# Mixing phase: the next group's rows, norm and exponentials inside the current group; expert rows scattered on writing and loaded plainly

## The diff under test

The expert phase now scatters each tile's rows: GpSimd writes them by an indirect DMA to the place of their token (`expert_rows`, addressed by `slot_dest`), so that the next phase loads them with plain loads on SyncE's queue. The block number in the slot table is stored plus one, so that an empty slot can be told and given a place of its own. The constants of the mixing (`mix_fac`, `mix_keep`) are made in the expert phase, and its block ends with `no_gpsimd_drain=True`. In the mixing the exponentials and the products have two buffers, VectorE adds the next group's rows between the two halves of the current mixing and does that group's statistics and norm around the current group's addition, and ScalarE takes the next group's exponentials between two copies of the switch layer. GpSimd's products wait until the norm of the group before is written. The loops over groups are unrolled. The switch weights lie in memory of the expert weights. Cut to its core (`turn_y(i, k)` holds the transposes of one half of y, `stats_of` and `normalise` the two parts of the old `layer_norm`, `mix(i, k)` the old mixing of one half; the first `body` is TensorE's, the second ScalarE's):

```diff
-        slot_block, slot_token = sb("slot_block", P, TILES), sb("slot_token", P, TILES, dt=U32)
+        slot_block, slot_token, slot_dest = sb("slot_block", P, TILES), sb("slot_token", P, TILES, dt=U32), sb("slot_dest", P, TILES, dt=U32)
+        own, empty = sb("own", P, TILES), sb("empty", P, TILES)
...
-        block = ctx.enter_context(nc.Block())
+        block = ctx.enter_context(nc.Block(no_gpsimd_drain=True))
...
-            def store(t, b):
-                sp.wait_ge(y_ready, t + 2)
-                sp.dma_start(g.slot_out[bass.ds(t * P, P), :], y_tok[:, b, :]).then_inc(stored[b], 16)
...
+            sp.dma_start(time_decay[:], g.dram["time_decay"]).then_inc(time_loaded, 16)
+            sp.dma_start(time_first[:], g.dram["time_first"]).then_inc(time_loaded, 16)
...
                     load(m * 2 + (b + 3), 1 - b)
-                    store(m * 2 + b, b)
-            store(TILES - 3, 0)
-            store(TILES - 2, 1)
-            store(TILES - 1, 0)
...
-            for t in range(TILES + 1):
+            def fetch(t):
                 if t >= 2:
                     pool.wait_ge(xT_ps, t - 1)
                 p.indirect_dma_start(x_tok[:, t % 2, :], None, g.xm_rows,
                                      bass.IndirectOffsetOnAxis(ap=slot_token[:, t % TILES:t % TILES + 1], axis=0))\
                     .then_inc(x_loaded[t % 2], 16)
-                if 6 <= t < 6 + len(FOLDS):
-                    fold(t - 6)
+
+            def store(t):
+                pool.wait_ge(y_ready, t + 2)
+                p.indirect_dma_start(g.expert_rows, bass.IndirectOffsetOnAxis(ap=slot_dest[:, t:t + 1], axis=0),
+                                     y_tok[:, t % 2, :], None).then_inc(stored[t % 2], 16)
+            for t in range(4):
+                fetch(t)
+            pool.wait_ge(dest_ready, 1)
+            for t in range(TILES):
+                if t + 4 <= TILES:
+                    fetch(t + 4)
+                store(t)
+                if 4 <= t < 4 + len(FOLDS):
+                    fold(t - 4)
...
+            act.wait_ge(time_loaded, 32)
+            nc.scalar.activation(fac[:, 1, :], time_decay[:], ACT.Exp).then_inc(mix_const, 1)
...
+            link(v.tensor_scalar(slot_block[:], block_of, SEQS + 0.5, -float(SEQS), ALU.is_ge, ALU.mult))
+            link(v.scalar_tensor_tensor(out=slot_block[:], in0=block_of, scalar=-1.0, in1=slot_block[:],
+                                        op0=ALU.add, op1=ALU.add))
+            link(v.tensor_scalar(slot_block[:], slot_block[:], 0.0, float(P), ALU.max, ALU.mult))
+            link(v.tensor_tensor(slot_token[:], slot_block[:], row_of, ALU.add))
             dve.sem_inc(slots_ready, 1)
+            link(v.tensor_copy(slot_block[:], block_of))
+            link(v.tensor_scalar(own[:], tile_iota[:], float(P), row_number[:, 0:1], ALU.mult, ALU.add))
+            link(v.tensor_scalar(empty[:], slot_block[:], 0.5, None, ALU.is_lt))
+            link(v.tensor_scalar(own[:], own[:], -float((TILES - 1) * P), None, ALU.add))
+            link(v.tensor_scalar(slot_block[:], slot_block[:], float(P), float((TILES - 1) * P), ALU.mult, ALU.add))
+            link(v.tensor_tensor(own[:], own[:], empty[:], ALU.mult))
+            link(v.tensor_tensor(slot_block[:], slot_block[:], row_of, ALU.add))
+            link(v.tensor_tensor(slot_dest[:], slot_block[:], own[:], ALU.add))
+            dve.sem_inc(dest_ready, 1)
...
+        ek, ekv = ([sb(f"{x}{b}", P, KD, GROUP, SP1) for b in range(2)] for x in ("k_ek", "k_ekv"))
+        eu, euv = ([sb(f"{x}{b}", P, KD, GT) for b in range(2)] for x in ("k_eu", "k_euv"))
...
-        w1, w2 = sb("s_w1", P, KD, FF), sb("s_w2", P, KF, D)
+        w1 = g.moe_w2[:, 0].rearrange("p a b -> p (a b)").rearrange("p (k f) -> p k f", k=KD)
+        w2 = g.moe_w2[:, 1]
...
+        rows = g.expert_rows[TILES * P:, :].rearrange("(c q p) d -> p c q d", c=2, p=P)
...
+            def load_rows(i):
+                for h in range(2):
+                    for c in range(2):
+                        sp.dma_start(back[:, c, 2 * h:2 * h + 2, :], rows[:, c, bass.ds(i * GROUP + 2 * h, 2), :])\
+                            .then_inc(gathered[h], 16)
+            load_rows(0)
...
+                sp.wait_ge(moe_added, i * (2 * GROUP))
+                load_rows(i)
                 sp.wait_ge(v_used, i)
                 load_v(i)
...
-                        p.indirect_dma_start(back[:, c, j, :], None, g.slot_out,
-                                             bass.IndirectOffsetOnAxis(ap=g.dest_at[:, n:n + 1], axis=0)).then_inc(gathered, 16)
...
+                    pool.wait_ge(n2_ready, i * GROUP)
...
-                    gather(i + 1)
-                root(i * 2 + 2)
-                if more:
-                    root(i * 2 + 3)
+                    root(i * 2 + 2)
+                root(i * 2 + 3 if more else i * 2 + 2)
...
-            def body(i, ffn, more):
-                if ffn:
+            def body(i):
+                if i:
                     pe.wait_ge(nT_used, i * KD)
-                turn(n_tok, n_ready, i, kT_ps)
-                if ffn:
-                    up(i - 1)
-                for k in range(KD):
-                    pe.wait_ge(y_ready, i * KD + (k + 1))
-                    for j in range(GROUP):
-                        last = nc.tensor.transpose(bank_y[j // 2][:, j % 2, P * k:P * k + P],
-                                                   num[:, k, P * j:P * j + P], g.ident[:])
-                last.then_inc(y_ps, 1)
-                if ffn:
+                    up(i - 1, 0)
+                turn_y(i, 0)
+                if i:
+                    up(i - 1, 1)
+                turn_y(i, 1)
+                if i:
                     down(i - 1, 0)
+                if i + 1 < GROUPS:
+                    pe.wait_ge(nT_used, i * KD)
+                    turn(n_tok, n_ready, i + 1, kT_ps)
+                if i:
                     down(i - 1, 1)
-                pe.wait_ge(ek_ready, i * (2 * KD) + 2 * KD)
+                if i + 1 < GROUPS:
+                    pe.wait_ge(ek_ready, (i + 2) * (2 * KD))
                 turn(n2_tok, n2_ready, i, nT_ps)
-                if ffn:
+                if i:
                     down(i - 1, 2)
                     down(i - 1, 3)
                 else:
                     pe.wait_ge(r.loaded, r.loads)
-            bodies(pe, body)
+            turn(n_tok, n_ready, 0, kT_ps)
...
+            def body(i):
+                if i:
                     gelu(i - 1)
                     keep_out(i - 1, 0)
+                if i + 1 < GROUPS:
+                    exps(i + 1)
+                if i:
                     keep_out(i - 1, 1)
                 act.wait_ge(nT_ps, i + 1)
                 for k in range(KD):
-                    s.copy(g.xm_feat[:, k, bass.ds(i * GT, GT)], bank_t[k][:]).then_inc(nT_used, 1)
-                if ffn:
+                    s.copy(g.xm_feat[:, k, i * GT:i * GT + GT], bank_t[k][:]).then_inc(nT_used, 1)
+                if i:
                     keep_out(i - 1, 2)
                     keep_out(i - 1, 3)
-            bodies(act, body)
+            exps(0)
+            for i in range(GROUPS):
+                body(i)
...
-                dve.wait_ge(gathered, i * (16 * 2 * GROUP) + 16 * 2 * GROUP)
...
+                        if c == 0 and j % 2 == 0:
+                            dve.wait_ge(gathered[j // 2], i * 32 + 32)
...
+            def mix(i, k):
+                b = i % 2
+                dve.wait_ge(ek_ready, i * 4 + (2 * k + 1))
...
-            layer_norm(0, 0, n_tok, n_ready)
...
-                layer_norm(i, 1, n2_tok, n2_ready)
...
-                    layer_norm(i + 1, 0, n_tok, n_ready)
+            dve.wait_ge(moe_added, 2 * GROUP)
+            stats_of(0)
+            normalise(0, 1, n_tok, n_ready)
+            for i in range(GROUPS):
+                more = i + 1 < GROUPS
+                mix(i, 0)
                 if more:
                     add_moe(i + 1)
-                    layer_norm(i + 1, 0, n_tok, n_ready)
-                assert link.n == VEC_STEPS - (0 if more else VEC_NORM), link.n
-            bodies(dve, body)
+                mix(i, 1)
+                if more:
+                    dve.wait_ge(moe_added, (i + 2) * (2 * GROUP))
+                    stats_of(i + 1)
+                add_mixed(i)
+                if more:
+                    normalise(i + 1, 2 * i + 2, n_tok, n_ready)
+                    dve.wait_ge(n_ready, (i + 2) * GROUP)
+                stats_of(i)
+                normalise(i, 2 * i + 3 if more else 2 * i + 2, n2_tok, n2_ready)
+                dve.wait_ge(n2_ready, (i + 1) * GROUP)
...
+        g.expert_rows = nc.dram_tensor("expert_rows", ((TILES + BLOCKS) * P, D), F32, kind="Internal").ap()
```

(144 more changed lines are left out.)

35 lines of the change are left out of this document (1 added, 34 removed).

## What the kernel has to compute

```python
x = x + mamba_moe(layernorm(x), ...)       # its last part adds, for each token, prob1 * expert_a(token) + prob2 * expert_b(token)
x = x + wkv(time_decay, time_first, k=layernorm(x), v=ctx_2048)
x = x + switch_ffn(layernorm(x), ...)      # top 2 of 8 experts route the tokens, one set of weights, Gelu

# wkv, along the 128 tokens of a sequence, per feature (here without the running maximum):
#   den_t = sum over s < t of exp(-exp(time_decay) * (t - 1 - s)) * exp(k_s) + exp(time_first + k_t)
#   num_t = the same sum with exp(k_s) * v_s, plus exp(time_first + k_t) * v_t
#   y_t   = num_t / den_t
```

## Where the time went without the edit

| | |
|---|---|
| time, median of 3 runs | 1265.28 us (1263.7 to 1271.91) |
| the profiled execution: own time / span | 1267.5 us / 1265.8 us |
| TensorE busy | 1066.8 us (84%) |
| VectorE busy | 624.2 us (49%) |
| ScalarE / GpSimd busy | 378.4 us / 298.6 us |
| mean granted clock of TensorE | 0.913 |
| expert phase, first gather to last copy | 292.1 to 585.5 us |
| mixing and switch, to the router's products | 591.2 to 766.9 us |

### Profiler output for the unedited kernel

The page is one execution under the profiler, slowest core; times in us unless marked ns, Lnnn a source line. Parts: engine busy times, 40 slices in busy tenths (PEclk is TensorE's granted clock), DMA queues, the critical chain, the costliest instruction groups (busy, mean ns, idle before and its releaser), DMA issues. The chain is left out here.

```text
span 1265.8 us, 17799 instructions
## 1 busy us (share of the span) xinstructions
PE 1066.8 (84%) x6284; PEld 766.1 (61%) x6285; DVE 624.2 (49%) x1364; ACT 378.4 (30%) x801; POOL 298.6 (24%) x354
## 2 busy tenths in 40 slices
PE   3798998936999999994058989678999968799998
PEld 2355655635999999994036654455666735365565
DVE  4775757443222222222786771464756739534422
ACT  2645455211222222221032232264443233111110
POOL 3123233321222211112443320213435600000000
PEclk9898999967999999997569999787889978899999
DMA  6000000045554554553210100300000012000000
GB/s 221 1 1 18 1 17 1 18 183 191 172 200 167 183 190 166 193 179 126 78 39 20 50 1 1 140 4 1 2 2 2 3 67 67 0 14 3 17 17 17
DMA packets 30888, 87.62 MB, mean 69 GB/s; under 512 B 5361, under 2 KB 18674, under 8 KB 23794
## 3 DMA queue, kind: packets, MB, share of 16 engines
q1 hardware_dynamic: 27378, 77.47, 17.3%
q0 software_dynamic: 3456, 9.44, 2.2%
HBM read 76.54 MB, written 10.35 MB: 69 GB/s over the span
## 5 line engine op out<-in xcount | busy, mean ns | idle before, releaser
L1036 PEld LDWEIGHTS e_bank_u<-e_x_feat,e_w 128*128 128x128 f32 x1248 | 146.7, 193 | 4.3 <-issue 1.3
L1036 PE MATMUL e_bank_u<-e_x_feat,e_w 128*128 128x128 f32 x1248 | 147.2, 277 | 1.8 <-ACT e_x_feat L1060 1.8
L1047 PE MATMUL e_bank_o<-moe_w,e_h_feat 128*128 x624 | 141.2, 379 | 0.6 <-DVE e_y_tok L1139 0.6
L1047 PEld LDWEIGHTS e_bank_o<-moe_w,e_h_feat 128*128 128x128 f32 x624 | 115.5, 190 | 15.1 <-issue 1.0
L1131 DVE SCALAR_TENSOR_TENSOR e_h_feat<-e_tanh,e_bank_u 128x512 f32<-128x512 f32 x78 | 53.7, 688 | 127.8 <-ACT e_tanh L1068 127.8
L1068 ACT ACTIVATE e_tanh<-e_bank_u 128x512 f32<-128x512 f32 x78 | 46.6, 597 | 212.8 <-PE e_bank_u L1036 212.8
L996 POOL DMA_INDIRECT e_x_tok<-xm_rows,e_slot_token x40 | 38.3, 959 | 224.9 <-PE e_bank_x L1025 217.3
L1669 POOL TENSOR_TENSOR g_qbd<-g_q_feat,g_head 128x1024 f32<-128x1024 f32 x32 | 63.6, 1992 | 83.9 <-PE g_bank_s L1790 63.5
L311 PE MATMUL bank_a<-h_feat,win 128*128 128x512 f32 x144 | 70.8, 635 | 5.7 <-DVE gate L658 5.7
L1139 DVE COPY e_y_tok<-e_bank_o 128x256 f32<-128x256 f32 x39 | 16.6, 425 | 95.4 <-PE e_bank_o L1047 95.4
L2391 PE MATMUL f_bank_g<-f_n_feat,moe_w 128*128 128x512 f32 x128 | 62.0, 608 | 1.2 <-ACT f_n_feat L2411 1.2
(11 more groups left out here) (410 smaller groups left out, 1881.0 us busy)
## 6 DMA issues: line engine op xcount, KB each, us to landing
e_w<-in_moe_w SPq DMA_DIRECT2D x39, 1024.0 KB, 4.8
moe_w<-in_moe_w SPq DMA_DIRECT2D x8, 1024.0 KB, 8.9
slot_out<-e_y_tok SPq DMA_DIRECT2D x39, 128.0 KB, 1.9
xm_rows<-xm_tok SPq DMA_DIRECT2D x4, 512.0 KB, 3.0
k_v_feat<-in_ctx_feat SPq DMA_DIRECT2D x4, 512.0 KB, 4.3
s_w<-in_switch_w SPq DMA_DIRECT2D x2, 1024.0 KB
moe_w<-in_ffn_w SPq DMA_DIRECT2D x2, 1024.0 KB, 10.4
c_c_tok<-in_ctx SPq DMA_DIRECT2D x4, 512.0 KB, 4.0
```

The lines of the kernel that those rows point to most:

```text
L1036: last = nc.tensor.matmul(bank_u[b][n][:, f, :], w1[b][:, k, P * (HALF * n + f):P * (HALF * n + f + 1)], x_feat[:, b, k, :], start=(k == 0 ...
L1047: last = nc.tensor.matmul(bank_o[1 - b][:], h_feat[:, 1 - b, f, :], w2[:, bass.ds(e, 1), f, :].rearrange("p a d -> p (a d)"), start=(f == ...
```

## Forecast, written ahead of the run

TensorE's empty start, VectorE pacing the first group and TensorE nearly pacing later ones were taken as bounds; 1265.3 - 9.5 - 10.5 + 0.5 = 1245.8, stated as 1247 us for the switch weights, range 1237 to 1259.

## On the chip

The kernel now needs 1.5% less time.

The changed kernel takes 1252.32 us (median of 4 runs, 1250.78 to 1252.55) beside 1268.60 us (median of 4, 1263.70 to 1275.96) for the kernel before. The ratio is 0.9853, with a 95% interval of 0.9825 to 0.9881: 15 to 22 us less. The profiled execution took 1252.55 us with a span of 1250.5 us; the one before had 1265.8 us.

The account below looks back on a forecast made before the run.

Parts of the forecast that it names:

- The start: Start of the mixing phase, TensorE empty: plain loads replace gathers, constants move out, first addition at about 595.5; sum -9.5 us.
- The joint of the two phases: End of expert phase: last scatter must land where a plain store did; earlier store of folded weights about pays for it.
- The groups: Mixing, first transpose to the router's products: 153.6 us before, 143 us after, -10.5 us.
- the next group's exponentials are ready in time: Mixing groups: after the change the next group's exponentials are ready when VectorE comes to them; part of the groups' -10.5 us.
- TensorE's work in the last two groups: Last two mixing groups: 38.7 us each before, with waits of 2.5 and 1.8; TensorE's work about 34.5 us each.
- The second group: Second group of the mixing: 39 us, as TensorE still waits for its norm.
- The first: First group of the mixing, VectorE setting the pace: about 35 to 36 us, including 2.5 for transpose and exponential.
- The switch weights: Start of mixing: their two megabytes may hold back the first exponentials; total said as 1247 instead of 1245.8 us.
- The entry of the expert phase: Before the experts: table work adds 0.5 us.
- The rival, scatters that hold up the expert tiles: Expert tiles: scatters delay gathers on the same queue, TensorE waits 1 us in each of 39, clock drops; about 1285 us; 0.05 slower by over 1%.

## Looking back

### Why the prediction was right, and which of its terms were off

The changed kernel is 16 us faster (1252.3 against 1268.6 us, ratio 0.9853, 0.9825 to 0.9881), and 1247 with 1237 to 1259 was forecast. The main cause has two parts. TensorE's empty start of the mixing phase is 10.6 us shorter (28.3 to 17.7 us before its first transpose), as plain loads replaced eight gathers and the block ends without a drain. The four groups of the mixing are 13.5 us shorter (153.6 to 140.2 us), 11.2 of them in the last two. There TensorE no longer waits for VectorE's second half of the mixing (4.9 us in both) nor for a Gelu (3.6 us), and no longer runs sixteen products at its lower clock (5.41 us instead of 3.72); VectorE no longer waits for exponentials (6.3 us ahead of the third group's first scan).

- **The start: right in sum.** A first addition about 9.5 us sooner was forecast; from the first issue of the phase it came 10.6 us sooner (14.2 to 3.6 us), and 1.5 us of that went again before the first transpose, since the second half of the rows lands 1.4 us after VectorE wants it. With the data path changed and the old order kept, the start from the first issue to the first transpose took 13.7 us, where the changed kernel takes 13.0 and the kernel before 22.0, so it is the data path's.
- **The joint of the two phases: even forecast, 1.5 us shorter measured.** The landing of the last scatter was to be paid for by the earlier store of the folded weights. The joint, from the last copy of the expert phase to the first DMA issue of the next, went from 6.2 to 4.7 us, and only because the block ends without GpSimd's drain: with the drain put back, the joint took 9.4 us instead of 4.7. Behind a scatter the drain would have taken back half of the start's gain. The line stood in the change, and the prediction gave it no term.
- **The groups: -10.5 forecast, -13.5 measured.** The forecast's terms add up to 143 to 144 us, of which 143 was taken; 140.2 was measured. The step that the next group's exponentials are ready in time, and that TensorE's waits go with it, was right. The mis-sized term is TensorE's work in the last two groups, put at 34.5 us each and measured at 33.5 and 32.7. It was worked out as what is left of 38.7 us without the waits, and what is left held 1.7 us of products at the lower clock in the last group (granted clock 0.50 from 749 to 752 us), which the change gave back as well; in the changed kernel that clock reads 1.00 through both groups. The other 1.2 us of the miss were not traced to one cause. The second group was put at 39 and took 37.6; the same sixteen products went from 5.41 to 3.72 us there. The first was put at 35 to 36 and took 36.5.
- **Why the Gelu wait went: not said.** Before, ScalarE spent 4.8 us at the head of a group on two table loads of 1.28 us each and four exponentials before its first Gelu (689.4 to 694.25 us), and TensorE waited 1.8 us for it. After, the exponentials and their table load stand between two copies of the group before, and the first Gelu starts without a wait of TensorE's.
- **The switch weights: 1.2 us forecast, about 0.5 measured.** Their two megabytes were to hold back the first exponentials. The first exponential started 0.6 us after the transposes ended instead of 0.1. It is part of the first group's 36.5 us.
- **What carries the groups: missed.** The prediction spoke of exponentials that are ready in time and not of GpSimd. With the products free to run as soon as they can, the groups took 151.3 us, not 140.2: the four operations of the norm took 4.99 us beside the products and 1.38 alone, in three of the four groups, and in one of these TensorE's granted clock fell to 0.50 behind the gaps (2.8 of the 11.1 us). VectorE and GpSimd hold each other up here operation by operation. The Trainium skill says this in SBUF — State Buffer, section "SBUF: two separate sides": the port pair that the two engines share is "an exclusive lock, not a bandwidth split", and one of them holds it for a whole instruction. The trace agrees: the four operations advance by one per product, 1.2 us each.
- **The data path inside the groups: missed.** With the new order and the old gathers the groups took 146.3 us. With the new data path and the old order they took 153.4, 0.2 less than before; with the new order the data path is worth 6 us, as the first group's products no longer stand behind eight gathers.
- **The entry of the expert phase: 0.5 us forecast, 2.3 measured.** 1.1 us is the clearing of the decay table, 0.92 us on VectorE ahead of the routing, which the prediction left out; 1.1 us is a first gather of tokens that is turned 6.3 us after its issue instead of 5.2. In the other kernels with the scatter the first gather was later still (7.1 to 7.3 us), and with the old store it took 5.1; why was not isolated.
- **The rival, scatters that hold up the expert tiles: did not happen.** From the first up product to the last copy the experts took 287.1 us after and 286.4 before, and 286.4 to 287.1 in three other kernels with scatters.

The changed stretches sum to -21.1 us against a forecast of -19.5. Part of that closeness is luck: the groups and the joint gave 4.5 us more than forecast, the entry of the expert phase took 1.8 more and the rest 1.0. It is luck too that the total holds without a word on GpSimd, as the one wait that keeps its products off the norm is worth 11.1 us. The two untouched stretches were 4.9 and 0.9 us longer in the profiled execution after, which is why the spans differ by 15.3 us. The first of them, with the same code, ended anywhere between 262.6 and 267.5 us in six traces.

### What to carry to other kernels

Work of GpSimd that may start early is not always best started early: here it slowed four short operations of VectorE that TensorE was waiting for, and one wait that put it behind them was worth 11.1 us. An order that fetches the next group early gains more with a data path that costs the same engines nothing; test the two alone and together, since in the groups the order alone gave 7.3 us, the data path alone 0.2 and both 13.5. When an engine's work is worked out as time less waits, look at its clock in that time as well. When stores move to GpSimd's queue, look at how the block ends.

### What the runs showed of the hardware

- Four tensor_scalar operations of 128x256 (1.38 us) took 4.99 us beside four products on GpSimd of 128x512, and a scan of 128x516 took 4.55 us instead of 1.23.
- The drain of GpSimd at the end of a block, behind a scatter, made the joint 4.8 us longer; without it the scatter landed 2.4 us after its issue.
- Two loads of 1 KB that were issued behind five of 1 MB on the same queue landed after 12.3 and 12.7 us; at the start of the mixing phase of the kernel before, such loads took 1.7 and 1.8 us.
- In the kernel before TensorE waited 2.4 to 2.5 us for the mixing in three groups. Behind two of these waits its granted clock fell to 0.50 for about 3 us and sixteen products took 5.41 us instead of 3.72; behind the third it stayed at 1.00.
- A table load of ScalarE took 1.28 us, on each change between exponentials and Gelu.
- The stretch ahead of the experts, whose code is the same in all six kernels traced, ended between 262.6 and 267.5 us.
